# Tile 5 normalized straight from PSUM, the first scan one slot earlier, and another order of GpSimd, ScalarE and TensorE work behind the last output projection

## The edit

Tile 5 is no longer copied to `oraw` by ScalarE; VectorE normalizes it from its PSUM bank, in slot 29 (the second of the last tile) and ahead of that slot's maximum, and the next tile's first product into the bank waits for that normalization. Scan 0 of part 0 stands in slot 29 in place of 30. Behind the last projection GpSimd makes the seed exponent of part 1 after three of the four `b_diag` and ahead of the first `dta`, and the fourth `b_diag` after the second `dta`; two waits are written out with it. On TensorE `u 5`, the `rows` products, the `mean` products and the reductions 3 to 7 of part 0 stand in other places, and the small `mean` step of VectorE comes one scan later. In the instruction streams of ScalarE only the copy of tile 5 is gone; everything else keeps its place there.

```diff
-          "dtx_cols": [28], "dtx_low": [28], "decay": [29, 29, 30, 30, 31], "u": [29], "scan": [30]}
+          "dtx_cols": [28], "dtx_low": [28], "decay": [29, 29, 30, 30, 31], "u": [29], "scan": [29]}
...
                 if name == "seed_decay":
                     pool.wait_ge(s_o, TILES)
+                    pool.wait_ge(s_dt[p], 1)
+                    pool.wait_ge(s_negA, 1)
...
-            for i in range(SG[LAST]):
+            for i in range(3):
                 tail(LAST, "b_diag", i)
+            tail(LAST, "seed_decay", 0)
             tail(LAST, "dta", 0)
-            tail(LAST, "seed_decay", 0)
             tail(LAST, "seed", 0)
-            for i in range(1, 4):
-                tail(LAST, "dta", i)
+            tail(LAST, "dta", 1)
+            tail(LAST, "b_diag", 3)
+            tail(LAST, "dta", 2)
+            tail(LAST, "dta", 3)
...
-                    if t >= 2 and c == 1:
+                    if 2 <= t < TILES - 1 and c == 1:
                         copy_o(t - 2)
...
-                o = oraw if t < TILES - 2 else o_of(t)
+                o = oraw if t < TILES - 3 else o_of(t)
                 if k == 0:
-                    if t < TILES - 2:
+                    if t < TILES - 3:
                         dve.wait_ge(s_oraw, t + 1)
...
-                    if t >= 2 and c == 1:
+                    if t == TILES - 1 and c == 1:
+                        for k in range(3):
+                            normalize_o(t - 2, k)
+                    if 2 <= t < TILES - 1 and c == 1:
                         normalize_o(t - 2, 0)
                     chunk_max(t, c)
-                    if t >= 2 and c == 1:
+                    if 2 <= t < TILES - 1 and c == 1:
                         normalize_o(t - 2, 1)
...
+            tail(LAST, "scan", 4)
             tail(LAST, "mean", 0)
-            for i in range(4, 8):
+            for i in range(5, 8):
                 tail(LAST, "scan", i)
...
-                if g == 0 and t < TILES - 1:
+                if g == 0 and t < TILES - 2:
                     wait(pe, s_oraw, t)
+                if g == 0 and t == TILES - 2:
+                    pe.wait_ge(s_o, t)
...
+                if name == "mean":
                     pe.wait_ge(s_dxL, NP)
...
-            tail(0, "u", 5)
             tail(0, "reduce", 0)
             transpose_o(last)
             project_out(last - 1)
             project_v(last)
+            tail(0, "u", 5)
             tail(0, "u", 6)
...
             tail(0, "reduce", 2)
+            tail(LAST, "rows", 0)
+            tail(0, "reduce", 3)
             tail(LAST, "dtx_cols", 0)
-            tail(0, "reduce", 3)
-            tail(LAST, "u", 0)
-            tail(LAST, "u", 1)
-            tail(LAST, "rows", 0)
-            tail(LAST, "u", 2)
-            tail(LAST, "u", 3)
+            tail(0, "reduce", 4)
+            tail(0, "reduce", 5)
+            for i in range(4):
+                tail(LAST, "u", i)
+            tail(LAST, "mean", 0)
             tail(LAST, "u", 4)
-            tail(0, "reduce", 4)
             tail(LAST, "u", 5)
-            tail(0, "reduce", 5)
+            tail(0, "reduce", 6)
             tail(LAST, "u", 6)
-            tail(0, "reduce", 6)
+            tail(0, "reduce", 7)
             tail(LAST, "u", 7)
-            tail(0, "reduce", 7)
```

## What the kernel has to compute

```python
# per core: x [64, 256], ctx [1601, 192]
def cross_attention(x, ctx):                      # 16 heads of 64
    q, k, v = x @ Wq, ctx @ Wk, ctx @ Wv
    attn = softmax(q @ k.T / 8)                   # per head, 64 x 1601
    return (attn @ v) @ Wo + bo

def selective_scan(x):                            # DIM 256, STATE 64
    xn = rmsnorm(x) * norm_w
    lo, Bs, Cs = split(xn @ x_proj_w.T)
    dt = softplus(lo @ dt_proj_w.T + dt_proj_b)
    A = -exp(A_log)
    for t in range(64):                           # h [256, 64]
        h = exp(dt[t][:, None] * A) * h + dt[t][:, None] * Bs[t] * xn[t][:, None]
        y[t] = h @ Cs[t]
    return (y + x * D) @ out_proj_w.T

x = x + cross_attention(layernorm(x), ctx)
x = x + selective_scan(layernorm(x))
x = x + quantized_linear(layernorm(x))            # blocks of 32, FP6 grid
```

## Where the time went without the edit

| | before |
|---|---|
| time, median of 3 runs | 180.06 us (179.74 to 180.38) |
| profiled execution, its own time | 180.8 us |
| its span on the slowest core (core 7) | 179.2 us |
| spans of the eight cores | 176.9 to 179.2 us |
| mean granted TensorE clock, by core | 0.857 to 0.875 |
| TensorE matmul busy | 149.1 us (83%) |
| VectorE busy | 99.9 us (56%) |
| ScalarE busy | 76.9 us (43%) |
| GpSimd busy | 62.1 us (35%) |
| TensorE's share of the chain that ended last | 71% |

### Profiler output for the unedited kernel

How to read it: one execution, slowest core, us unless ns; L and a number is a source line. 1 busy time by engine, 2 the same in 40 slices (tenths; PEclk the granted TensorE clock), 3 DMA queues, 4 the chain that set the end, 5 groups by cost and what they waited for, 6 DMA issues and landing times.

```text
span 179.2 us, 3491 instructions; the slowest of 8 cores (176.9 to 179.2 us)
## 1 busy us (share of the span) xinstructions
PE 149.1 (83%) x969; PEld 134.4 (75%) x969; DVE 99.9 (56%) x213; ACT 76.9 (43%) x217; POOL 62.1 (35%) x87
## 2 busy tenths in 40 slices
PE   5645999899999999999999707998987299999423
PEld 5634998798989999998999606997875188888211
DVE  1281646587475385665563893147726566592451
ACT  2132078777547455445456710725124388310010
POOL 4054053732102000001156995011527899700000
PEclk9955599999999999999999965559999855699975
DMA  3999999200000000000070000000001600000000
GB/s 73 222 277 309 291 314 209 59 0 0 4 0 5 0 4 0 4 0 4 2 234 0 4 0 0 2 0 2 4 0 39 197 4 2 0 2 0 5 0 15
DMA packets 6289, 10.23 MB, mean 57 GB/s; under 512 B 925, under 2 KB 3902, under 8 KB 6142
## 3 DMA queue, kind: packets, MB, share of 16 engines
q1 hardware_dynamic: 6270, 10.00, 20.2%
HBM read 9.92 MB, written 0.08 MB: 56 GB/s over the span
## 4 chain that ended last, share of the span: by engine, by line
PE 71%; DVE 8%; issue 5%; DMA 4%; SPq 3%; POOL 3%; ACT 2%; DVEq 0%; ACTq 0%; POOLq 0%
PE bank L1292 12%; PE bank L1432 8%; PE bank L1275 7%; PE bank L1294 5%; DMA decay<-wq 4%; PE bank L1343 4%; PE bank L1256 4%; PE bank L1414 4%; PE bank L1262 3%; PE bank L1259 3%; PE bank L1265 3%; PE bank L1266 3%; DVE olow L978 3%; PE bank L1326 2%; PE bank L1329 2%
## 5 line engine op out<-in xcount | busy, mean ns | idle before, releaser
L1292 PE MATMUL bank<-rows,ptH 128*128 128x386 f32 (+1 forms) x104 | 35.9, 395 | 0.7 <-DVE qpL L939 0.7
L953 DVE TENSOR_REDUCE cmax<-bank 128x1 f32<-128x384 f32 (+2 forms) x32 | 18.1, 566 | 16.5 <-PE bank L1266 16.3
L1294 PE MATMUL bank<-rows,ptL 128*128 128x194 f32 (+1 forms) x104 | 27.3, 262 | 0.0
L718 ACT ACTIVATE ptH<-bank 128x384 fp32r<-128x384 f32 (+1 forms) x32 | 16.5, 518 | 24.7 <-PE bank L1275 24.5
L964 DVE TENSOR_TENSOR ptL<-bank,ptH 128x384 fp32r<-128x384 f32 (+1 forms) x32 | 18.7, 586 | 12.4 <-ACT ptH L718 12.3
L1067 DVE TENSOR_TENSOR_SCAN state<-decay,bank 128x512 f32<-128x512 f32 x16 | 19.0, 1209 | 7.9 <-PE bank L1417 5.0
L1292 PEld LDWEIGHTS bank<-rows,ptH 128*128 128x128 f32 (+1 forms) x104 | 20.9, 201 | 0.9 <-issue 0.9
L1294 PEld LDWEIGHTS bank<-rows,ptL 128*128 128x128 f32 (+1 forms) x104 | 21.2, 204 | 0.2
L1275 PE MATMUL bank<-ident,prob 128*128 128x128 f32 (+1 forms) x104 | 17.9, 293 | 0.0
L1432 PE MATMUL bank<-decay,ident 128*128 128x256 f32 x64 | 17.7, 415 | 0.0
L710 ACT ACTIVATE prob<-bank,nmax 128x384 f32<-128x384 f32 (+2 forms) x32 | 17.3, 593 | 0.7 <-DVE nmax L957 0.6
(11 more groups left out here) (243 smaller groups left out, 283.5 us busy)
## 6 DMA issues: line engine op xcount, KB each, us to landing
decay<-wq SPq DMA_DIRECT2D x4, 256.0 KB, 7.9
decay<-wk SPq DMA_DIRECT2D x4, 256.0 KB, 7.9
wo_s<-wo SPq DMA_DIRECT2D x1, 1024.0 KB, 10.5
bcr<-bc_scratch SPq DMA_DIRECT2D x2, 512.0 KB, 4.5
ct<-bc_scratch SPq DMA_DIRECT2D x2, 512.0 KB, 5.0
state<-ctxT SPq DMA_DIRECT2D x4, 192.0 KB, 6.6
bcr<-ctx SPq DMA_DIRECT2D x2, 288.0 KB, 10.4
state<-ctxT SPq DMA_DIRECT2D x2, 256.0 KB, 5.8
```

Source lines behind the costliest of these rows:

```text
L953: ins = dve.tensor_reduce(cmax[:, t % 2, c:c + 1], bank[c][:, 0:n], AX.X, ALU.max)
L1292: pe.matmul(o_of(t)[:, 0:RW], ptH[i % PT_BUFS][0:m, k, :], rows[0:m, k0 + k, :], start=k0 + k == 0, stop=False)
L1294: last = pe.matmul(o_of(t)[:, 0:RH], ptL[i % PT_BUFS][0:m, k, :], rows[0:m, k0 + k, 0:RH], start=False, stop=k0 + k == KT - 1)
```

## Forecast, written ahead of the run

The prediction took TensorE to bound the attention slots, standing still in two places. From 180.1 us it took 10 us for the last slots and 4 us behind the last projection: 166 us, between 161.5 and 171.5.

## Measured

New time over old: 0.933, so faster.

| | before | after |
|---|---|---|
| time, median of 4 runs | 179.9 us | 167.87 us (167.48 to 168.18) |
| ratio, 95% interval | | 0.933 (0.930 to 0.937) |
| profiled execution: span on its slowest core | 179.2 us (core 7) | 166.3 us (core 0) |
| spans of the eight cores | 176.9 to 179.2 us | 163.5 to 166.3 us |
| mean granted clock, by core | 0.857 to 0.875 | 0.908 to 0.937 |

The change takes 12.0 us off. The work is nearly the same: TensorE runs its 969 matmuls as before, in 7.2 us less of busy time, because more of them ran at 2.4 GHz. The title names ScalarE among the engines with another order behind the last projection; the diff moves nothing there, and of ScalarE's stream only the copy of tile 5 is gone. Lines of the kernel after bear other numbers: L978 of before is L982, L1304 is L1314, L1414 is L1425, L792 is L796 and L631 is L633.

A forecast was written before the change was run, and what follows sets the result against it.

The forecast's parts named there:

- The stall goes with the PSUM source: Last attention slots: VectorE's 5.29 us scaling of tile 5 was expected to lose its stall, as PSUM scalings took 0.42 us.
- The sum of the last slot: Last attention slots: 6.6 + 5.4 - 2 = 10 us saved, all on the path.
- 6.6 us of waiting: Last attention slots: TensorE's 6.57 us wait for scan 0, counted as saved.
- 5.4 us by the clock: Behind TensorE's wait: the 12 us of work from 109 to 121 us shrink to some 7 at full clock.
- 2 us given back: ScalarE still waits for GpSimd's fourth and fifth dta, ahead of tile 5's copy and the last tile's exponentials: about 2 us.
- Scan 0 ends near 101.7 us: Last attention slots: scan 0, one slot earlier and without the stall, ends near 101.7 us.
- The first u of part 1 comes 1.2 us earlier: Behind the last projection: seed exponent two GpSimd operations earlier, so the first u comes about 1.2 us earlier.
- The clock should hold: Behind the last projection: with the earlier seed exponent and reductions put into the gap, TensorE's clock should not fall to 0.50.
- The second place: Behind the last projection, where TensorE restarts at 143.7 us at clock 0.50: of some 5 us, 4 counted as saved.
- The total: Whole kernel: 180.1 - 10 - 4 = 166 us, between 161.5 and 171.5.
- The strongest way to a slower kernel: New waits keep TensorE at clock 0.50 from slot 30 through the last reduction: about 20 us more, 186 us; slower: 0.02.

## Looking back

### Why the prediction was right, and where it was not

**The main cause.** In the last attention slot of the kernel before, VectorE's scaling of tile 5, from SBUF to SBUF, took 5.29 us instead of 0.31 us while GpSimd ran its instructions without a gap. All eight cores show it (5.28 to 5.29 us). TensorE, which waits for a scan behind it, stood still for 6.57 us, and ran the 12 us that followed at 1.2 GHz. The windows of the kernel before behind 113 us have PEclk 0.50 with TensorE busy throughout:

```profile
113.00:117.00 4.00, 4.00 (x19) 4.00 (x18) 0.78 (x2) 2.81 (x6) 0.00 (x0) 0.50 0.00 0
117.00:121.00 4.00, 4.00 (x18) 3.90 (x18) 1.80 (x2) 1.10 (x2) 0.61 (x1) 0.50 0.00 0
```

With the normalization of tile 5 from its PSUM bank as the only edit, the kernel took 172.01 us for 180.29 us: 8.3 us of the 12.0 us. With one wait that makes GpSimd pause, and VectorE's work as it was, the scaling took 0.33 us and the kernel 175.73 us for 180.29 us, which shows that GpSimd is what holds it.

The Trainium skill, page SBUF — State Buffer, section Who interferes with whom, says that VectorE's second port pair is GpSimd's too, that a scaling from SBUF to SBUF can take both pairs while the form with an accumulator can't, that an instruction with two SBUF inputs contends with GpSimd's reads, and that whoever issues first blocks the other. By these rules the traces agree three times: the plain scaling was held (5.29 us), the form with an accumulator was not (0.41 us), and the multiply-and-add behind it was (4.58 us). In the length of the block they do not: the same section of that page of the Trainium skill has the pair held for the whole instruction of the one that issued first, and the plain scaling was held through five GpSimd instructions behind the one that was running; the measurement decides. The Trainium skill, page VectorE: DVE Perf Modes, section Why PSUM operands drop a tier, says that a PSUM operand rules out the mode that takes both ports; the trace has 0.42 us from PSUM and 0.31 us from SBUF, so the source that is slower by itself was the faster choice here.

**The stall goes with the PSUM source: right.** It was foreseen from two earlier scalings from the bank, 0.42 us each; the third took 0.42 us too.

**The sum of the last slot, 6.6 us of waiting and 5.4 us by the clock saved, 2 us given back, 10 us in all: right, its terms less so.** The stretch from GpSimd's first dta to part 1's projection went from 37.9 to 27.8 us, 10.1 us. The wait shrank by 6.1 us (6.57 to 0.45 us), and 1.2 us were given back. That leaves 5.2 us for the clock and smaller waits. The errors of 0.5 and 0.2 us on one side and 0.8 us on the other cancel, which is luck. Of the 1.2 us, 0.73 us are of the foreseen kind: they were ended by ScalarE's copy of tile 5's transpose, which stood behind an exponential that waited for GpSimd's fourth dta. The other 0.47 us were ended by the exponentials of the last tile, and a wait for GpSimd's fifth dta, which had been foreseen there, did not show: that dta ended at 105.7 us, and the exponentials began at 107.48 us.

**Scan 0 ends near 101.7 us: wrong by 1.2 us.** In the kernel after it started at 101.66 us and ended at 102.87 us, since VectorE's maximum and subtraction of that slot still stand ahead of it. TensorE lost 0.45 us to this. The slot of scan 0 was also worth nothing by itself: moved alone, it left the time at 180.38 us for 180.29 us.

**The first u of part 1 comes 1.2 us earlier: right.** From part 1's projection to it are 8.2 us for 9.4 us.

**"The clock should hold" behind the projection: this step failed.** The prediction filled the gap ahead of the first u with reductions and took the clock to be safe. In the kernel after it holds for the first 4 us behind the first u (1.00 from 133 to 137 us), and is 0.69 in the next 4 us and 0.50 from 141 to 145 us. What it overlooked is that the third u needs the last scan of part 0, which VectorE runs behind the first scan of part 1; TensorE stood still for 2.19 us there. With these two scans swapped the third u had no wait, the fourth one of 0.40 us, and the kernel took 165.78 us for 167.87 us, yet the clock fell in that kernel too, so the wait is a cost by itself and not shown to be the reason for the clock. The second place was mis-sized with it: 4 us were counted, 3.3 us are seen from part 1's projection to the output projection (33.1 to 29.8 us), and the new order alone brought 2.9 us (177.42 us for 180.29 us). On top of the PSUM edit it and scan 0's slot together bring 4.1 us (172.01 to 167.87 us); how far that differs from 2.9 us is within the intervals.

**The total.** 166 us were predicted and 167.87 us measured, inside the range. 14 us were counted, 12.0 us came. The two stretches of the profiled executions are together 13.4 us shorter (10.1 + 3.3), the spans of their slowest cores 12.9 us: ahead of the first dta 0.4 us are added, and behind the output projection 0.15 us. The timed runs have 12.0 us; where the rest lies stays open.

**The strongest way to a slower kernel**, new waits that keep the clock at 0.50 from slot 30 on, did not come about: the idle times of the last slot were 0.45, 0.73 and 0.47 us, and the clock stayed at 1.00 through it. That the clock can fall behind a wait of this kind is seen in the kernel where GpSimd pauses: behind 2.02 us of idle time five of eight cores fell to 0.50.

### What to carry to other kernels

Look for one instruction whose maximum is far from its median: here one of six, 5.29 us beside 0.31 us, was worth 8 of 180 us, more than its own length, because the idle time that it made on TensorE was followed by 12 us at half the clock. Where VectorE must run beside a long row of GpSimd instructions, try a source in PSUM (0.42 us here), or a gap in GpSimd's row where VectorE's instruction comes (0.33 us); another form of the instruction may only move the stall to the next one, as it did here (4.58 us, and 179.46 us for the kernel). And when an edit shortens one stretch, measure the next: moving a scan alone won 2.1 us ahead of part 1's projection and lost 2.5 us behind it on the slowest core, and the time stayed.

### What the runs showed of the hardware that was not expected

The stall is longer than one instruction of GpSimd. VectorE's scaling and GpSimd's rows in the timeline of the kernel before (L414 is a dta, L420 a b_diag):

```profile
100.16 5.29 DVE L978 TENSOR_SCALAR olow<-oraw,rinv 128x192 f32<-128x192 f32 x1
...
99.33 1.05 POOL L420 TENSOR_TENSOR qpH<-qpL,same_token 96x512 fp32r<-96x512 f32 x1
100.34 1.02 POOL L414 TENSOR_TENSOR decay<-dt_part,negA 128x496 f32<-128x496 f32 x1
101.33 1.04 POOL L420 TENSOR_TENSOR qpL<-qpL,same_token 96x512 fp32r<-96x512 f32 x1
102.33 1.01 POOL L414 TENSOR_TENSOR decay<-dt_part,negA 128x496 f32<-128x496 f32 x1
103.31 1.04 POOL L420 TENSOR_TENSOR qpL<-qpL,same_token 96x512 fp32r<-96x512 f32 x1
104.31 4.08 POOL L414 TENSOR_TENSOR decay<-dt_part,negA 128x496 f32<-128x496 f32 x4
```

The scaling began at 100.16 us, inside a GpSimd instruction, and was held through five more of about 1.0 us each. It ended at 105.45 us, between two dta; up to there dta and b_diag had taken turns. The four dta in a row from 104.31 us on took 4.08 us, for 3.96 us in the kernel after, and the longest dta is 1.13 us where the median is 1.02 us, which looks like the hand-over. In the kernels with scan 0 moved, with the new order behind the projection and with the accumulator form the stall ended at the same place, behind the fifth dta. The multiply-and-add that came behind the plain scaling, among dta only, took 0.70 us, and with GpSimd's pause ahead of it 1.12 us, so it was held for no more than one instruction. Why VectorE gets in at some of GpSimd's boundaries and not at others was not tried, and stays open.

The same idle time does not always cost the same clock: 2.02 to 2.03 us of it in one execution left three cores at 2.4 GHz and took five to 1.2 GHz, 4.2 us apart by part 1's projection. Behind 1.45 us, with tile 5 from PSUM alone, all eight cores stayed at 2.4 GHz through the last slot.
